# Decay rows spread by DMA through DRAM instead of by TensorE products, with parts of the scan's preparation drawn ahead

## What was changed

The three bfloat16 parts, the constant that picks rows and the TensorE products that spread them are gone. The sums' rows are copied once from PSUM, stored to DRAM by DMA and read back with one broadcast DMA for each tile straight into `m_s`, where the relu then runs in place. The sums are formed in another bank, right behind the projections, and the dt chain is put earlier on VectorE for that. The relus of tile 0, half of the turns of x, and the input products of tiles 0 and 1 (from x and dt) run ahead of the scan. In the scan the skip product of tile 0 stands ahead of its state product and that of tile 1 ahead of the first head product. The turn of B and the ranks use other banks, and B times C follows the turn of B.

```diff
@@ sync
+            def spread_rows(g, tiles):
+                if tiles[0] == 0:
+                    sp.wait_ge(s_row.sem, s_row.of(g))
+                    sp.dma_start(sums_dram[g].rearrange("t h l -> (t h) l"), cum_row[:]).then_inc(row_out.sem, 16)
+                    if g:
+                        sp.wait_ge(m_y.sem, m_y.of(g - 1))
+                    sp.wait_ge(row_out.sem, row_out.of(g))
+                for t in tiles:
+                    sp.dma_start(m_s[:, t], sums_dram[g, t].unsqueeze(0).to_broadcast([P, HEADS, P])).then_inc(rows_in_m[t].sem, 16)
...
+                spread_rows(f, range(0, 1))
                 move_c(f)
+                spread_rows(f, range(1, TILES))
@@ scalar
+            def drops(g, t):
+                act.wait_ge(rows_in_m[t].sem, rows_in_m[t].of(g))
...
+                        ins = act.activation(m_s[:, t, h, :], m_s[:, t, h, :], ACT.Relu,
+                                             scale=-1.0, bias=cum[:, t, h:h + 1])
...
                 shared_act(g, 1)
+                drops(f, 0)
+                early, late = PAIRS
+                rows_of_x(f, early)
                 conv_act(f, 4)
                 shared_act(g, 2)
-                token_major(f)
+                rows_of_x(f, late)
+                rows_of_b(f)
@@ scalar, scan
-                act.wait_ge(m_cum.sem, m_cum.of(g))
...
+                decays(g, 0)
+                for t in range(1, TILES):
+                    drops(g, t)
+                    decays(g, t)
@@ vector, front
                 dt_before(g)
+                dt_after(g)
                 conv_taps(g, 2)
+                scan_in(g)
                 conv_taps(g, 3)
                 conv_taps(g, 4)
-                dt_after(g)
-                scan_in(g)
+                inputs(g, range(0, 2))
@@ vector, tail_and_front
                 attention_sums(g)
+                dt_after(f)
                 attention_out(g)
...
                 conv_taps(f, 3)
+                scan_in(f)
                 choose_max(g)
-                dt_after(f)
                 choose(g)
                 shared_mult(g, 0)
                 conv_taps(f, 4)
                 shared_mult(g, 1)
+                inputs(f, range(0, 1))
                 place(g)
+                inputs(f, range(1, 2))
                 shared_mult(g, 2)
-                scan_in(f)
@@ vector, scan_in
-                rows = C[1][0:TH, 2 * TH:2 * TH + P]
-                dve.tensor_copy(cum_parts[0:TH, :], rows).then_inc(s_parts.sem, 1)
...
+                dve.tensor_copy(cum_row[:], A[1][0:TH, 2 * TH:2 * TH + P]).then_inc(s_row.sem, 1)
@@ tensor, tail_and_front
                 project_z(f)
+                decay_sums(f)
                 turn_xf(g)
                 logits(g)
                 shared_in(g, 0)
                 shared_in(g, 1)
+                turn_x(f, early)
                 ranks(g)
-                shared_in(g, 2)
-                token_major(f)
-                scan_in(f)
+                shared_up(g, 2, 0)
+                turn_x(f, late)
+                turn_b(f)
+                shared_up(g, 2, 1)
+                b_times_c(f)
@@ tensor, scan
-                rows(g, 0)
                 for t in range(TILES):
                     inter(g, t)
                     if t == 0:
-                        rows(g, 1)
+                        skip(g, 0)
                     new_state(g, t)
-                    skip(g, t)
-                    if t + 2 < TILES:
-                        rows(g, t + 2)
+                    if t != 1:
+                        skip(g, max(t, 1))
                     if t % 2 and g:
                         shared_out(g - 1, (t - 1, t))
                     heads_out(g, t)
```

More of the change, by code:

```diff
@@ L181, in decoder_layer @@
         e_tot = sb("e_tot", [P, TILES, HALF])
[L182 to L184 removed]
+        cum_row = sb("cum_row", [TH, P])
+        total = sb("total", [P, TILES, HEADS])
         xdec = sb("xdec", [P, TILES, INNER])
@@ L299, in decoder_layer @@
         m_cum = signal("m_cum", 3)
-        s_cum = signal("s_cum", 2)
-        s_parts = signal("s_parts", 6)
+        s_cum = signal("s_cum", 3)
+        s_row = signal("s_row", 1)
+        row_out = signal("row_out", 1, 16)
+        rows_in_m = [signal(f"rows_in_m{t}", 1, 16) for t in range(TILES)]
         s_ecum = signal("s_ecum", 4)
@@ L514, in _ @@
             sp.dma_start(w_in_s[:], w_in).then_inc(s_w_in.sem, 16)
-            for dst, src in ((pick_s, picks), (skip_w_s, skip_w), (norm_w_s, norm_w), (w_out_s, w_out), (gate_s, gate_t),
+            for dst, src in ((skip_w_s, skip_w), (norm_w_s, norm_w), (w_out_s, w_out), (gate_s, gate_t),
                              (gate_b_s, gate_b)):
@@ L565, in front @@
                 sp.wait_ge(s_blank.sem, s_blank.of(0))
+                spread_rows(g, range(0, 1))
                 move_c(g)
+                spread_rows(g, range(1, TILES))
             def tail_and_front(g, f):
@@ L904, in small_exp, with rows_of_x @@
                 act.activation(dt_u[:], dt_abs[:], ACT.Exp, scale=-1.0).then_inc(s_u.sem, 1)
-            def token_major(g):
-                for t in range(TILES):
+            def rows_of_x(g, tiles=ALL):
+                for t in tiles:
                     act.wait_ge(t_x.sem, t_x.of(g, t + 1))
@@ L924, in front, with decays @@
                 gate_z(g)
-                for c in range(2, CB):
-                    conv_act(g, c)
-                token_major(g)
+                conv_act(g, 2)
+                conv_act(g, 3)
+                rows_of_x(g)
+                conv_act(g, 4)
+                drops(g, 0)
+                rows_of_b(g)
+            def drops(g, t):
+                act.wait_ge(rows_in_m[t].sem, rows_in_m[t].of(g))
+                if t == 0:
+                    act.wait_ge(s_cum.sem, s_cum.of(g, 2))
+                for half in range(2):
+                    for j in range(HEADS // 2):
+                        h = half * (HEADS // 2) + j
+                        ins = act.activation(m_s[:, t, h, :], m_s[:, t, h, :], ACT.Relu,
+                                             scale=-1.0, bias=cum[:, t, h:h + 1])
+                    ins.then_inc(s_drop.sem, 1)
+            def decays(g, t):
+                for half in range(2):
+                    act.wait_ge(s_drop.sem, s_drop.of(g, 2 * t + half + 1))
+                    pair = m_s[:, t, half * (HEADS // 2):(half + 1) * (HEADS // 2), :]
+                    act.activation(pair, pair, ACT.Exp, scale=-1.0).then_inc(s_decay.sem, 1)
             def scan(g):
                 act.wait_ge(s_cum.sem, s_cum.of(g))
-                act.wait_ge(m_cum.sem, m_cum.of(g))
                 act.activation(e_cum[:].rearrange(flat), cum[:].rearrange(flat), ACT.Exp).then_inc(s_ecum.sem, 1)
@@ L936, in scan @@
                     side = slice(half * STATE, (half + 1) * STATE)
[L937 to L952, removed]
+                    act.activation(e_tot[side], total[side, :, half * HALF:(half + 1) * HALF], ACT.Exp).then_inc(s_ecum.sem, 1)
+                decays(g, 0)
+                for t in range(1, TILES):
+                    drops(g, t)
+                    decays(g, t)
             def out_side(g, f, tiles=ALL):
@@ L1201, in dt_after, with inputs @@
                                   ALU.mult).then_inc(s_dt.sem, 1)
-            def inputs(g):
-                for t in range(TILES):
+            def inputs(g, tiles):
+                for t in tiles:
                     dve.wait_ge(s_xs.sem, s_xs.of(g, t + 1))
+                    if t == 0:
+                        dve.wait_ge(s_dt.sem, s_dt.of(g))
                     if g and t == 0:
                         dve.wait_ge(s_xdec.sem, s_xdec.of(g - 1))
+                        dve.wait_ge(m_y.sem, m_y.of(g - 1))
                     dve.tensor_tensor(per_head(xdt[:, t, :]), per_head(xs[:, t, :]), heads(dt[:, t, :]),
@@ L1272, in scan_start @@
                 dve.wait_ge(s_gm.sem, s_gm.of(g))
-                inputs(g)
+                inputs(g, range(2, 3))
             def masked_decay(g, t):
@@ L1307, in scan @@
                     masked_decay(g, t)
+                    if t == 0:
+                        inputs(g, range(3, TILES))
                     next_state(g, t)
@@ L1425, in place @@
                 for t in tiles:
-                    if t % 2 == 0:
-                        dve.wait_ge(m_rank.sem, m_rank.of(g, pair_end(t)))
+                    if t == tiles[0]:
+                        dve.wait_ge(m_rank.sem, m_rank.of(g, tiles[-1] + 1))
                     dve.scalar_tensor_tensor(out=fits[:, t, :], in0=rank(t), scalar=float(CAP),
@@ L1685, in project_dt, with turn_x @@
                 ins.then_inc(m_dt.sem, 1)
-            def token_major(g):
-                pe.wait_ge(s_z.sem, s_z.of(g))
-                for t in range(TILES):
+            def turn_x(g, tiles=ALL):
+                for t in tiles:
                     if t == 0:
+                        pe.wait_ge(s_z.sem, s_z.of(g))
```

(69 more changed lines are left out.)

70 lines of the change are left out of this document (30 added, 40 removed).

## The program it belongs to

```python
xs, Bm, Cm = xBC[..., :512], xBC[..., 512:576], xBC[..., 576:]   # after conv and silu
dt = softplus(dt + dt_bias)
A = -exp(A_log)
X, a = xs * dt[..., None], dt * A
A_cum = cumsum(a)                                  # inside a chunk, per head
L = exp(A_cum[l] - A_cum[s]) for s <= l            # decay between two tokens
Y_diag = einsum('bcln,bcsn,bhcls,bcshp->bclhp', C, B, L, X)
states, Y_off = ...                                # what is carried between chunks
y = Y_diag + Y_off + D_skip * xs
```

## Baseline

| what | value |
|---|---|
| time, median of 3 runs | 479.22 us (475.82 to 479.44) |
| the profiled execution | 475.85 us, span 474.0 us |
| PE busy | 406.6 us (86%) |
| PE weight loads | 284.1 us (60%) |
| DVE busy | 274.6 us (58%) |
| ACT busy | 214.2 us (45%) |
| POOL busy | 226.3 us (48%) |
| chain that ended last | PE 60%, DVE 13%, ACT 7%, issue 5%, DMA 4%, POOL 3%, SPq 3% |

### Profiler output for the unedited kernel

The page is one execution under the profiler, slowest core; times in us unless marked ns, Lnnn a source line. Parts: engine busy times, 40 slices in busy tenths (PEclk is TensorE's granted clock), DMA queues, the critical chain, the costliest instruction groups (busy, mean ns, idle before and its releaser), DMA issues.

```text
span 474.0 us, 8112 instructions
## 1 busy us (share of the span) xinstructions
PE 406.6 (86%) x2164; PEld 284.1 (60%) x2164; DVE 274.6 (58%) x934; ACT 214.2 (45%) x579; POOL 226.3 (48%) x238
## 2 busy tenths in 40 slices
PE   0988999899899989989998988999689989999800
PEld 0346777654686755458775545788575567777600
DVE  3686646679953577896448578764636233444400
ACT  1557835574943556586264565823213103323200
POOL 3221651130344566735355375976657764553630
PEclk9996899999799989988999899799659999999955
DMA  8502370590101125010010001001920669998235
GB/s 255 175 1 70 132 268 2 186 306 12 28 1 44 57 77 179 3 25 1 1 47 2 1 5 28 0 3 47 294 76 4 161 169 284 261 279 253 71 65 114
DMA packets 37077, 47.25 MB, mean 100 GB/s; under 512 B 10183, under 2 KB 31988, under 8 KB 36560
## 3 DMA queue, kind: packets, MB, share of 16 engines
q1 hardware_dynamic: 28416, 42.38, 28.4%
q0 software_dynamic: 8624, 4.43, 5.5%
HBM read 29.07 MB, written 36.16 MB: 138 GB/s over the span
## 4 chain that ended last, share of the span: by engine, by line
PE 60%; DVE 13%; ACT 7%; issue 5%; DMA 4%; POOL 3%; SPq 3%; POOLq 0%; DVEq 0%; ACTq 0%
PE bank L1975 8%; PE bank L1782 6%; PE bank L1662 5%; PE bank L1933 4%; PE bank L1775 4%; PE bank L1675 4%; PE bank L1987 3%; PE bank L1817 3%; PE bank L1986 2%; PE bank L1635 2%; PE bank L1763 2%; PE bank L1963 2%; PE bank L1741 2%; ACT m_s L946 2%; DMA y_off<-expert_rows 2%
## 5 line engine op out<-in xcount | busy, mean ns | idle before, releaser
L716 POOL DMA_INDIRECT expert_rows<-xf,slot_i x96 | 100.6, 1048 | 34.5 <-issue 26.7
L1158 DVE SCALAR_TENSOR_TENSOR conv<-raw,conv_w_s,conv 128x512 f32<-128x512 f32 x60 | 44.7, 750 | 14.2 <-ACT conv L895 12.8
L727 POOL TENSOR_TENSOR xdec<-xdt,e_end 128x512 f32<-128x512 f32 x15 | 21.7, 1445 | 53.4 <-issue 34.2
L1675 PE MATMUL bank<-xnt,w_in_s 128*128 128x512 f32 x80 | 40.6, 648 | 1.0 <-ACT xnt L876 1.0
L946 ACT ACTIVATE m_s<-bank,cum 128x128 f32<-128x128 f32 x128 | 35.0, 398 | 8.2 <-PE bank L1741 8.0
L734 POOL TENSOR_TENSOR y_off<-y_off,zs 128x512 f32<-128x512 f32 x12 | 18.9, 1573 | 35.0 <-DVE y_off L1302 35.0
L1782 PEld LDWEIGHTS bank<-xdt,m_s 128*128 128x128 f32 x256 | 31.3, 197 | 0.3
L1782 PE MATMUL bank<-xdt,m_s 128*128 128x64 f32 x256 | 31.5, 277 | 0.0
L1817 PE MATMUL bank<-w_out_s,yg_t 128*128 128x256 f32 x128 | 29.8, 380 | 0.0
L1662 PE MATMUL bank<-w_in_s,xnt 128*128 128x512 f32 x64 | 28.5, 595 | 1.2 <-ACT zs L883 1.2
L1043 ACT ACTIVATE xdec<-bank 128x256 f32<-128x256 f32 x28 | 10.8, 385 | 41.4 <-PE bank L1963 41.3
(11 more groups left out here) (218 smaller groups left out, 903.9 us busy)
## 6 DMA issues: line engine op xcount, KB each, us to landing
m_s<-w_main SPq DMA_DIRECT2D x16, 496.0 KB, 4.0
expert_rows<-blank SPq DMA_DIRECT2D x8, 642.0 KB, 4.8
y_off<-expert_rows SPq DMA_DIRECT2D x22, 160.5 KB, 4.1
expert_rows<-blank SPq DMA_DIRECT2D x4, 802.5 KB, 9.4
raw<-w_main SPq DMA_DIRECT2D x6, 496.0 KB, 4.1
conv<-w_main SPq DMA_DIRECT2D x6, 496.0 KB, 3.4
x_s<-x SPq DMA_DIRECT2D x4, 512.0 KB, 4.6
out<-o_s SPq DMA_DIRECT2D x4, 512.0 KB, 2.9
```

Source lines behind the costliest of these rows:

```text
L716: pool.indirect_dma_start(out=rows_dram, out_offset=bass.IndirectOffsetOnAxis(ap=slot_i[:, b, t, k:k + 1], axis=0), in_=xf[:, b, t, :], in ...
L1158: dve.scalar_tensor_tensor(out=conv[:, c, :], in0=raw[:, c, j:j + GROUP], scalar=conv_w_s[:, c, j:j + 1], in1=conv[:, c, :], op0=ALU.mult, ...
L1675: ins = pe.matmul(DD[c % 2][:], w_in_s[:, k, INNER + c * P:INNER + (c + 1) * P], xnt[:, k, :], start=(k == 0), stop=(k == KD - 1))
```

## Timing with the edit

Faster: a run takes 3.3% less time than it did.

| | before | changed |
|---|---|---|
| median of the runs | 479.33 us | 459.4 us (457.6 to 460.65) |
| ratio of the runs | | 0.9669, 95% interval 0.9624 to 0.9715 |
| the same on another chip, later | | 0.959, 95% interval 0.9485 to 0.9695 |
| profiled span | 474.0 us | 458.3 us |

The kernel became 3.3% faster, 15.7 us by the two profiled spans. The median lies 0.6 us under the forecast's lower end of 460; by the ratio, 0.9669 of the 479.22 us known before, it is 463.4 us. One of the four runs before lay in a second, slower state (492.26 us), which the median counts and the ratio leaves out. Repeated on another chip beside the later experiments, the changed kernel took 456.61 us against 478.76. The forecast was 467.

The account below looks back on a forecast made before the run. TensorE, busy 86% of the span, was taken to set the end, standing behind a ladder at each of four turns. Gains of 3 + 4 + 4 + 2.5 = 13.5 us, less 1, led to 467 us, range 460 to 475.

Parts of the forecast that it names:

- the turn would be 10.2 us before and about 5.7 of its work after: Last turn of B to first head product: 10.2 us apart before; 5.7 us of work stays between them after.
- 3.6 us a turn: Gain per turn from tail to scan: 10.2 less 5.7, less 0.9 for sums paid earlier on TensorE.
- rung: One step TensorE stands behind between last turn of B and first head product: decay sums, splitting, row products, 2.19 us relus.
- the rest of a scan gives 0.4 us a group: Rows of the later tiles, after the turn, were to give some 0.4 us more, making 4 us.
- The middle rounds, 4 us each: The two rounds between first front and last scan: 3.6 us from the turn plus some 0.4 from later tiles' rows.
- the row products are little of TensorE's limit: Row products on TensorE: 0.61 and 0.85 us of the turn's stretch, about 3.5 us a group, taken away.
- The first front, 3 us: First group's front: last convolution block delayed by the dt chain, so a gain of perhaps 3 us.
- The last scan, 2.5 us: Last group's scan: GpSimd's scatters stand in the way, so a gain of 2.5 us is counted.
- The reserve of 1 us for fuller engines: Whole kernel: 1 us taken off the summed gain of 13.5 us because the engines are fuller.
- The sum: Whole kernel's gain: 3 + 4 + 4 + 2.5 = 13.5 us, less 1 for the fuller engines.
- The way to the slower side: Row tile's store and read-back, some 7 us, might stall every turn 5 us more: about 486 us; slower over 1%: 0.04.

## Looking back

### Why the forecast was right in direction and size, and where its reasons were wrong

Four groups of four tiles pass through the kernel. The turn is here the stretch from the last turn of B, where a group's front ends, to the first head product of its scan, where the outputs begin; the step is the way from the first to the second tile's head products.

**Main cause.** The turn took 10 us in the kernel before, because three legs of nearly equal length ran side by side: VectorE's (split of the sums 1.6 us, mask of B times C, four input products 3.77, masked decay 2.06), ScalarE's behind the split (row products, relus 2.19, exponentials 1.2), and TensorE's own work, at half clock behind its waits. VectorE's, ScalarE's and TensorE's timelines of the kernel before:

```profile
207.99 0.22 DVE L1258 CAST cum_parts<-cum_rest 32x128 bf16<-32x128 f32 x1
...
209.18 3.77 DVE L1208 TENSOR_TENSOR xdt<-xs,dt 128x512 f32<-128x512 f32 x4
212.87 2.06 DVE L1277 TENSOR_TENSOR m_s<-m_s,gm 128x1024 f32<-128x1024 f32 x1
```

```profile
210.72 1.20 ACT L952 ACTIVATE m_s<-m_s 128x512 f32<-128x512 f32 x2
```

```profile
214.39 1.06 PE L1741 MATMUL bank<-cum_parts,pick_s 96*128 96x128 bf16 x8
215.25 2.18 PE L1782 MATMUL bank<-xdt,m_s 128*128 128x64 f32 x16
```

The exponentials are done at 211.92 us, but the masked decay that needs them starts at 212.87, right behind the input products, and ends at 214.93. TensorE, at half clock, comes to the head product 0.3 us after that and does not wait for it: its own leg was the last by 0.3 us, and VectorE's would have been with the clock held, as the kernel before with eight added transposes showed (turn 9.78 us, with a wait for VectorE). The change shortened all legs at once. In the third group the turn fell to 7.1 us with 1.9 of other work in it, and the granted clock stayed at 2.4 GHz through it. The largest single part is the move of VectorE's input products ahead of the scan: with them alone put back, the changed kernel took 470.93 us instead of 456.61 on the same chip, against 478.76 for the kernel before. It is needed, but not enough: moved alone in the kernel before, it gave 0.9976 of the time, nothing that can be told, since the split, rows and relus and TensorE at half clock then held the turn (10.49 us). Holding the clock alone gave 0.9996. Which other part the early input products need beside them was not tried: no run joins them in the kernel before with the held clock, or with the rows by DMA.

**That the turn would be 10.2 us before and about 5.7 of its work after: right.** The changed turn is 7.13 us less 1.89 of moved shared-expert work, so 5.2. TensorE's first inter product took 0.63 us and not the 1.3 counted, and the masked decay, 2.06 us beside GpSimd and not the 1.4 counted, held the head product back by 0.30. With the 0.9 us of the sums paid earlier, the forecast has 3.6 us a turn; the second and third group gave 3.7 each (2.57 and 2.92, with the 1.89, less 0.80 and 1.13 in the stretch where the sums are formed now).

**What the forecast took the turn to consist of: incomplete.** Its list of what stands between the last turn of B and the first head product has the sums, the splits, the row products and the relus, and leaves out the four input products, the costliest rung (3.77 us). It says that the change moves them, but gives that no price; the sum came out because it was worked from what TensorE has left to do after the change, and not from the rungs. Of the rungs that it names, the relus are the longest (2.19 us), and they cost nothing that can be told when they alone were put back into the scan: the kernel took 457.26 us, 0.9614 of before, and the third group's turn grew by 0.55. The split and the rows do matter, as the run with the input products moved alone shows.

**That the rest of a scan gives 0.4 us a group: the term that was too small.** In the second and third group the step gave 1.6. The row products of a later tile are 0.45 of it. Another 1.1 is the second tile's skip product: the forecast counts it among what stands in the new turn, but does not take it out of the step, where it stood before.

**Beyond these, the tails.** From the turn of the router's input to the last turn of B the changed kernel needs 1.76, 3.43 and 4.01 us less in the three tails. Of each, 1.89 is the shared-expert work that now stands in the turn and is no gain. The rest is -0.1, 1.5 and 2.1, and the forecast has no term for it. VectorE's dt chain ahead of the attention output, alone in the kernel before, shortened the same stretch by 1.4 to 2.0, since it then no longer stands between the router's maximum and its choice, and yet ended at 1.0036 of the time. In the first of the three tails the wait for the rows, told below, most likely used the gain up.

**The middle rounds, 4 us each: too small for these two reasons.** They gave 5.2 and 6.8: 3.7 and 3.7 in the turn less the sums, 1.6 and 1.6 in the step, and the tail's -0.1 and 1.5.

**That the row products are little of TensorE's limit: supported.** 128 products of the same shape put back into the changed kernel cost at most about 5 us (462.51 us, 0.970 of before). The kernel before with three quarters of its row products left out took 488.36 us, 1.026 of its time: TensorE stood idle more, and in the third group the clock stayed at half for some 13 us instead of 7. The forecast had no term for the clock. It priced its skips at full clock, which came true only because the waits went too.

**The first front, 3 us: too large.** Its turn gave 2.5 and its step 1.9, but the last turn of B came 2.35 later, so the first head product is only 0.14 us earlier, and the whole group gave 1.95. As the forecast said, the last convolution block is late behind the dt chain: ScalarE, which takes it behind its copies of x, ends it at 42.06 us instead of 37.08. What it did not have is the wait behind that. C is moved by DMA from this block, and TensorE stands 1.62 us for it ahead of B times C, which it did not do before:

```profile
44.41 1.85 PE L1764 MATMUL bank<-c_t,conv 64*128 64x128 f32 x7 [1.62 <-DMA c_t<-conv]
```

**The last scan, 2.5 us with GpSimd's scatters in the way: the size about right (2.2 by its last head product), the mechanism shown.** Its turn is 8.99 us instead of 7.13 and the clock falls behind it. With two scatters moved behind the first two decayed inputs, this turn and the step behind it are 4.7 us shorter together, and the kernel took 455.17 us, 0.9559 of before. Ahead of them, the scatters delay GpSimd's products, which then run beside VectorE's third input product and stretch it from 0.69 to 3.63 us. That the size came out is luck: against its 4 us for a middle round the forecast allowed 1.5 for the scatters, where they cost 4.7, and the tail's 2.1 and the step's 1.1, which it did not count, made up for most of that.

**The reserve of 1 us for fuller engines.** Apart from that collision no cost of this kind shows. The mean granted clock rose from 0.911 to 0.923.

**The sum.** The forecast's 12.5 us stand against 15.7 by the profiled spans: its first front was 1 us too large, its middle rounds together 4 too small, and its turn right.

**The way to the slower side came in one group only.** A broadcast read of 512 KB took 5.2 us to land, longer than the 4.0 assumed, but it was issued early enough: the relus of tile 0 waited for it in the second group alone, 1.83 us. There the chain shows the store and the read (start us, us, what):

```profile
104.16 4.19 DMA decay_sums<-cum_row
108.41 3.39 DMA m_s<-decay_sums
112.13 2.14 ACT m_s L951 x7
```

There the store of 16 KB took 4.19 us, behind the fills of the table, the last of which landed at 108.17. In the other groups the read was issued 1.4 to 1.8 us after the store.

### What to carry to other kernels

Before shortening a turn between stages, list for every engine what it has to do in it, and compare the ends of these legs: here VectorE's and TensorE's ended 0.3 us apart, and ScalarE's, with the masked decay of 1.2 us that needs it, would have ended some 2 us earlier. Shortening VectorE's alone gave nothing, nor did holding TensorE's clock alone (ScalarE's alone was not tried), and all together gave 3.3%. Look on the engine's own timeline for work that merely stands in the turn and depends on nothing there (the input products), since it need not be on the ladder that one has in mind. When a piece of work is moved from one stretch to another, write it down in both: the skip product moved into the turn was 1.1 us that the next stretch gained. And do not expect that less TensorE work is less time: here leaving products out added waiting, the half clock lasted longer, and the next tile paid.

### What the runs showed of the hardware

- TensorE's granted clock fell to 0.50 (1.2 GHz) at 209 us in the kernel before, after waits that were each under a microsecond (0.25 and 0.63 us), and came back some 7 us later. With eight added transposes in the second of these waits it stayed at 1.00 (2.4 GHz). After waits of 1.25 and 1.81 us, with the input products put back in the changed kernel, it fell as well. In the changed kernel itself it stayed at 1.00 over a wait of 0.39 us and one of 0.30.
- A VectorE product of two SBUF tiles, 128 x 512 in float32, takes 0.68 us alone and took 3.63 us while GpSimd ran three products of its own; the mask of 128 x 1024 took 1.21 alone and 2.06 beside GpSimd. The Trainium skill, page "SBUF — State Buffer", section "Who interferes with whom", says that a VectorE instruction with two SBUF inputs contends with a GpSimd instruction that reads SBUF, and that the port pair they share is an exclusive lock. The traces agree: VectorE's product ends at 282.17, only after GpSimd's three have ended at 281.62. By its record it began first (278.54, GpSimd's first 278.98) and yet ended last, so the trace does not show by what order the pair was given.
- Eight relus of a 128 x 128 block take 2.43 us from SBUF, against 2.18 from PSUM.
- A DMA store of 16 KB took 4.19 us while fills of the table were still landing (the last at 108.17 us, the store at 108.35); in the other groups the read that waits for the store was issued 1.4 to 1.8 us after it. Four broadcast reads of 512 KB a group took 3.4 to 7.8 us each to land.
